# First-pass q and v of one sequence left in PSUM for VectorE, a new order of the work, and 26 products on ones at TensorE's start

### What is the reference?

```python
x = x + mamba(layernorm(x))            # conv over 4 tokens, silu, scan over 16 states, gate
x = x + ffn(layernorm(x))              # "a" in the kernel's plans
x = x + linear_attention(layernorm(x)) # "l": elu(q)+1, elu(k)+1, kv, its own layernorm
x = x + ffn(layernorm(x))              # "c"

def ffn(x):
    h = rmsnorm(x) * gamma1
    q = (h @ Wq + bq).reshape(b, t, 16, 8)
    k, v = split(((h @ Wdown + bdown) @ Wup + bup).reshape(b, t, 16, 16))
    att = softmax(einsum('bthd,btgd->bthg', q, k) / sqrt(8))   # heads against heads, for each token
    x = x + einsum('bthg,btgd->bthd', att, v).reshape(b, t, 128) @ Wo + bo
    gate = softmax(rmsnorm(x) * gamma2 @ Wg + bg)
    return x + einsum('btd,edf,bte->btf', rmsnorm(x) * gamma2, We, gate)   # 8 experts
```

### Which lines change?

VectorE's products of q with k and of the probabilities with v, in layer a of sequence 0, read q and v in PSUM. Both lie one after the other in the same bank, so that v waits for VectorE's products with q; the scores move to the other bank, and the sums there wait for the scores to be used. VectorE makes two of that pass's four qk products instead of four, and GpSimd the other two; VectorE's score reductions there go from two to three, its sums from one to two. GpSimd adds three pairs of weighed states instead of four. In the later layers tiles and experts are dealt out anew (in layer c VectorE gates three experts instead of seven). VectorE fills the tile of ones first, and TensorE begins with 26 bf16 products of that tile instead of two f32 products of loaded weights. The plans' full new order is longer; its lines are cut to those named here.

```diff
@@ -39,65 +39,66 @@
 POOL_PLAN = """
...
-m1.u:0 m0.w:10 m0.w:11 m0.w:12 m0.w:13 m0.y:12 m0.w:14 m0.w:15 m1.w:0 m1.w:1 m1.y:0 m1.w:2 m1.w:3 a0.rstd m1.w:4
-m1.w:5 m1.y:4 a0.rstd_ln m1.w:6 m1.w:7 m1.w:8 a0.pv:0 m1.w:9 m1.w:10 m1.w:11 a0.pv:1 a0.pv:2 m1.w:12 m1.w:13 m1.y:12
-m1.w:14 m1.w:15 a0.rstd2 a0.xx1 a0.share:0 a0.share:1 a0.share:2 a0.share:3 a1.rstd a1.rstd_ln a0.share:5 a0.share:7
...
+m1.w:4 m1.w:5 m1.w:6 a0.rstd_ln a0.qk:0 m1.w:7 m1.w:8 a0.qk:3 m1.w:9 m1.w:10 m1.w:11 a0.pv:0 a0.pv:1 a0.pv:3 m1.w:12
+m1.w:13 m1.w:14 m1.w:15 a0.rstd2 a0.xx1 a0.share:0 a1.rstd a1.rstd_ln a0.share:2 a0.share:3 a0.share:5 a0.share:7
...
 VECTOR_PLAN = """
...
-m1.scan:7 a0.qk:0 a0.qk:1 m1.scan:8 a0.shift:0 a0.qk:2 m1.scan:9 m1.bx:10 m1.scan:10 a0.shift:1 a0.score:2 m1.scan:11
-a0.qk:3 a0.shift:2 a0.score:3 m1.scan:12 a0.shift:3 m1.bx:13 m1.scan:13 a0.pv:3 a0.total a0.sum:3 a0.o m1.scan:14
...
+m1.scan:7 a0.qk:1 m1.scan:8 a0.qk:2 m1.scan:9 m1.bx:10 a0.shift:0 m1.scan:10 a0.score:1 a0.shift:1 m1.scan:11
+a0.score:2 a0.shift:2 a0.score:3 a0.shift:3 m1.scan:12 a0.pv:2 m1.bx:13 m1.scan:13 a0.sum:1 a0.sum:3 a0.total a0.o
...
-c0.gate c1.score:3 c1.shift:3 c1.pv:1 c1.pv:2 c1.total c1.sum:2 c1.sum:3 c1.o c0.gated:4 c0.gated:6 c0.gated:7
-c1.norm2 c1.logits c1.gate c1.gated:0 c1.gated:1 c1.gated:5 c0.y:0 c1.gated:7 c0.y:1 c1.y:0 c1.y:1
...
+c1.pv:2 c0.gate c1.pv:3 c1.sum:2 c1.sum:3 c1.total c1.o c1.norm2 c1.logits c1.gate c1.gated:0 c1.gated:1 c1.gated:6
...
 SCALAR_PLAN = """
...
-c0.gated:0 c0.gated:1 c1.prob:1 c1.prob:2 c1.prob:3 c0.gated:2 c0.gated:3 c0.gated:5 c1.oT c1.x1 c1.squares c1.x1T
...
+c1.prob:1 c1.prob:2 c1.prob:3 c0.gate c0.gated:0 c0.gated:1 c0.gated:2 c0.gated:3 c0.gated:4 c0.gated:5 c1.oT
...
 TENSOR_PLAN = """
...
-m1.but:3 m0.out m1.b:4 m1.y:1 m1.but:5 m1.y:2 m1.y:3 a0.turn m1.but:6 a0.lat a0.q m1.b:7 a0.v a0.k m1.y:5 m1.but:8
-m1.but:9 a0.score:0 m1.y:6 m1.y:7 m1.b:10 a0.score:1 m1.but:11 m1.y:8 m1.y:9 a0.sum:0 m1.b:13 m1.but:12 m1.y:10
...
+m1.but:3 m0.out m1.b:4 m1.y:1 m1.y:2 m1.but:5 m1.but:6 a0.turn m1.y:3 m1.y:4 m1.b:7 a0.lat a0.q a0.k m1.but:8 m1.but:9
+m1.y:5 m1.y:6 m1.b:10 a0.score:0 m1.but:11 m1.y:7 m1.y:8 m1.y:9 a0.v m1.b:13 m1.y:10 m1.but:12 m1.y:11 a0.sum:0
...
@@ -251,7 +252,7 @@
                 self.v_bank = (self.low if b == 0 else self.extra, self.extra)
                 self.sum_bank = (self.high if b == 0 else self.low, self.low)
                 ring = (self.extra + 1, self.high)
-                self.score_ring = ((self.low,) if b == 0 else ring, ring)
+                self.score_ring = ((self.high,) if b == 0 else ring, ring)
                 self.xin, self.xa, self.xb = (sb(name + n, [P, TILES, D]) for n in ("xin", "xa", "xb"))
                 self.xl, self.xo = self.xin, self.xa
                 arena = sb(name + "arena", [P, 26 * TOK])
@@ -696,12 +697,14 @@
         @block.vector
         def _(dve):
 
+            dve.memset(ones[:, :], 1.0).then_inc(s_ones.sem, 1)
             for s in seqs:
                 dve.memset(s.m_nT[:, 0:CONV - 1], 0.0)
                 dve.memset(s.dt_lo[96:P, :], 1.0)
                 dve.memset(s.latT[LAT:LAT + 1, :], 1.0)
             for h in range(HALVES):
-                dve.memset(d_a[:, :, h, 0:1], 0.0)
+                ins = dve.memset(d_a[:, :, h, 0:1], 0.0)
+            ins.then_inc(s_ones.sem, 1)
             for s in seqs:
                 for n, eps in enumerate((LN_EPS, RMS_EPS, RMS_EPS * LN_EPS / (1.0 + RMS_EPS))):
                     dve.memset(s.mv[:, :, 2 + n:3 + n], eps)
@@ -709,7 +712,6 @@
             dve.memset(minus_rest[0:32, :], 0.0)
             dve.memset(minus_rest[32:64, :], -1.0)
             dve.memset(minus_rest[64:96, :], -1.0)
-            dve.memset(ones[:, :], 1.0).then_inc(s_ones.sem, 1)
 
             def taps(b):
 
@@ -922,11 +924,12 @@
                 if step == "qk":
                     dve.wait_ge(*projected(Q_COPIED, b, p, "q"))
                     dve.wait_ge(s["k_ready"].sem, s["k_ready"].at(p))
-                    multiply_qk(dve, b, s, p, c, s.q if (b, p) == (0, 0) else by_tile(low)).then_inc(s["qk_by_vector"].sem, 1)
+                    multiply_qk(dve, b, s, p, c, by_tile(low)).then_inc(s["qk_by_vector"].sem, 1)
                 if step == "score":
 
                     dve.wait_ge(*qk_made(b, p, c))
-                    dve.wait_ge(*projected(V_COPIED, b, p, "v"))
+                    if s.v_bank[p] != low:
+                        dve.wait_ge(*projected(V_COPIED, b, p, "v"))
                     if c >= len(s.score_ring[p]):
                         dve.wait_ge(s["shifted"].sem, s["shifted"].at(p, c - len(s.score_ring[p]) + 1))
                     link(dve, s.steps, dve.tensor_reduce(
@@ -943,7 +946,7 @@
                 if step == "pv":
                     dve.wait_ge(s["prob_ready"].sem, s["prob_ready"].at(p, c + 1))
                     dve.wait_ge(*projected(V_COPIED, b, p, "v"))
-                    multiply_pv(dve, b, s, p, c, s.v if (b, p) == (0, 0) else by_tile(s.v_bank[p])).then_inc(s["pv_by_vector"].sem, 1)
+                    multiply_pv(dve, b, s, p, c, by_tile(s.v_bank[p])).then_inc(s["pv_by_vector"].sem, 1)
                 if step == "sum":
 
                     dve.wait_ge(*pv_made(b, p, c))
@@ -1084,7 +1087,7 @@
                     act.activation(s.z_t[:, h, :], bank[:, s.z_bank[h], :], ACT.Tanh, scale=0.5).then_inc(s_zt.sem, 1)
                 if step == "dt_low":
                     act.wait_ge(s_xp.sem, s_xp.at(b))
-                    act.wait_ge(s_ones.sem, 1)
+                    act.wait_ge(s_ones.sem, 2)
                     act.activation(s.dt_lo[96:96 + RANK, :], bank[96:96 + RANK, s.xp_bank, :], ACT.Copy) \
                         .then_inc(s_dtl.sem, 1)
                 if step == "bc":
@@ -1239,7 +1242,6 @@
 
         @block.tensor
         def _(pe):
-            pe.wait_ge(s_early.sem, 16)
             pe.wait_ge(s_ones.sem, 1)
 
             def mm(out, lhsT, rhs, start=True, stop=True):
@@ -1262,8 +1264,10 @@
                 mm(bank[:, b, :], ones[:, 0:P], row[name][:, None, :].broadcast_to([96, TILES, D]), start, False)
 
 
-            for _ in range(2):
-                mm(bank[:, bx_bank, :], ident, in_w[:, 0:TOK])
+            for _ in range(26):
+                mm(bank[:, bx_bank, :], ones[:, 0:P], ones[:, :])
+            pe.wait_ge(s_early.sem, 16)
+            pe.wait_ge(s_ones.sem, 2)
 
             def mamba(b, s, step, k):
                 low, high = s.low, s.high
@@ -1458,6 +1462,8 @@
                     pe.wait_ge(s["lat_ready"].sem, s["lat_ready"].at(p))
                     if s.v_bank[p] == low:
                         pe.wait_ge(*projected(Q_COPIED, b, p, "q"))
+                        if vector_qk(b, p):
+                            pe.wait_ge(s["qk_by_vector"].sem, vector_qk(b, p))
                     for c in range(TILES):
                         ins = mm(bank[:, s.v_bank[p], D * c:D * c + D], s.latT[:, P * c:P * c + P],
                                  up_w[:, 3 if by_vector(VECTOR_SUM, b, p, c) else 1, :])
@@ -1466,7 +1472,8 @@
                 if step == "score":
 
                     pe.wait_ge(*qk_made(b, p, c))
-                    pe.wait_ge(*projected(V_COPIED, b, p, "v"))
+                    if s.v_bank[p] != low:
+                        pe.wait_ge(*projected(V_COPIED, b, p, "v"))
                     if c >= len(s.score_ring[p]):
                         pe.wait_ge(s["shifted"].sem, s["shifted"].at(p, c - len(s.score_ring[p]) + 1))
                     for e in range(HD):
@@ -1478,6 +1485,8 @@
                     pe.wait_ge(*pv_made(b, p, c))
                     if s.sum_bank[p] == low and vector_qk(b, p):
                         pe.wait_ge(s["qk_by_vector"].sem, vector_qk(b, p))
+                    if s.sum_bank[p] == high:
+                        pe.wait_ge(s["shifted"].sem, s["shifted"].at(p))
                     for g in range(H):
                         ins = mm(bank[:, s.sum_bank[p], D * c:D * (c + 1)], ident, s.products[:, c, D * g:D * (g + 1)],
                                  g == 0, g == H - 1)
```

More of the change, by code:

```diff
@@ L41 @@
 POOL_PLAN = """
-m0.rstd m0.pick m1.rstd m1.taps:0 m1.taps:1 m0.w:0 m0.w:1 m0.w:2 m0.w:3 m0.w:4 m0.w:5 m0.w:6 m0.w:7 m0.w:8 m0.w:9
-m1.u:0 m0.w:10 m0.w:11 m0.w:12 m0.w:13 m0.y:12 m0.w:14 m0.w:15 m1.w:0 m1.w:1 m1.y:0 m1.w:2 m1.w:3 a0.rstd m1.w:4
-m1.w:5 m1.y:4 a0.rstd_ln m1.w:6 m1.w:7 m1.w:8 a0.pv:0 m1.w:9 m1.w:10 m1.w:11 a0.pv:1 a0.pv:2 m1.w:12 m1.w:13 m1.y:12
-m1.w:14 m1.w:15 a0.rstd2 a0.xx1 a0.share:0 a0.share:1 a0.share:2 a0.share:3 a1.rstd a1.rstd_ln a0.share:5 a0.share:7
-l0.xb l0.rstd a1.qk:2 a1.qk:3 a1.pv:0 a1.pv:2 a1.rstd2 a1.xx1 a1.share:0 a1.share:1 a1.share:2 a1.share:3 a1.share:5
@@ L47 @@
-a1.share:7 l1.xb l1.rstd l0.out_rstd c0.rstd c0.rstd_ln c0.qk:1 c0.qk:2 c0.pv:1 l1.out_rstd c1.rstd c1.rstd_ln c1.qk:2
-c1.qk:3 c0.rstd2 c1.pv:0 c0.xx1 c0.share:0 c1.pv:3 c0.share:1 c0.share:2 c0.share:3 c0.share:4 c0.share:5 c1.rstd2
```

(69 more changed lines are left out.)

### What did one profiled run look like?

One profiled execution on the slowest core, in us unless ns is written; L12 is line 12 of the kernel. 1 busy time (PEld: TensorE's weight loads), 2 busy tenths in 40 slices (PEclk: granted clock), 3 DMA queues, 4 the chain that ended last, 5 costly groups with the idle time before them and its releaser, 6 DMA issues. The chain is left out here.

```text
span 342.9 us, 4282 instructions; the slowest of 8 cores (337.9 to 343.1 us)
## 1 busy us (share of the span) xinstructions
PE 273.0 (80%) x1442; PEld 189.2 (55%) x1442; DVE 271.7 (79%) x402; ACT 182.7 (53%) x418; POOL 224.6 (66%) x135
## 2 busy tenths in 40 slices
PE   2884689789787889398889788969578988879793
PEld 1331334344335466365847566849346887669582
DVE  4537999999979699999964379985548999999543
ACT  2389898989677891572332754023266105443251
POOL 2421458669698994949995898407833840899475
PEclk9987699989999999879999999989969999999898
DMA  5804014222223321011000000000000000000002
GB/s 142 222 1 127 1 31 86 70 60 92 65 86 70 79 66 40 31 45 50 0 0 2 1 2 0 0 2 1 0 2 0 0 2 1 2 0 4 0 0 61
DMA packets 8341, 12.37 MB, mean 36 GB/s; under 512 B 950, under 2 KB 3638, under 8 KB 8192
## 3 DMA queue, kind: packets, MB, share of 16 engines
q1 hardware_dynamic: 8320, 12.11, 13.0%
HBM read 11.52 MB, written 0.59 MB: 35 GB/s over the span
## 5 line engine op out<-in xcount | busy, mean ns | idle before, releaser
L649 POOL TENSOR_TENSOR weighed<-hs,c_sb 128x1024 f32<-128x1024 f32 x32 | 83.3, 2616 | 27.2 <-DVE hs L844 18.3
L1246 PE MATMUL bank<-q_arena,early 128*128 128x128 f32 (+2 forms) x472 | 87.4, 338 | 7.8 <-DVE q_arena L532 2.7
L844 DVE TENSOR_TENSOR_SCAN hs<-d_a,bank 128x1024 f32<-128x1024 f32 x32 | 72.3, 2277 | 5.7 <-ACT d_a L1122 3.0
L1246 PEld LDWEIGHTS bank<-q_arena,early 128*128 128x128 f32 x472 | 64.9, 193 | 20.2 <-issue 4.8
L1246 PE MATMUL bank<-weighed,early 128*128 128x512 f32 x112 | 56.7, 637 | 2.8 <-POOL weighed L649 1.8
L1246 PEld LDWEIGHTS bank<-late,q_arena 128*128 128x128 f32 x388 | 47.5, 196 | 10.5 <-issue 6.1
L1246 PE MATMUL bank<-late,q_arena 128*128 128x128 f32 (+1 forms) x388 | 49.2, 279 | 3.6 <-ACT q_arena L1234 2.1
L1122 ACT ACTIVATE d_a<-q_arena,middle 128x511 f32<-128x511 f32 x64 | 41.8, 710 | 13.1 <-DVE hs L844 13.1
L691 POOL TENSOR_TENSOR q_arena<-q_arena 128x512 f32<-128x512 f32 x25 | 31.7, 1268 | 12.5 <-DVE q_arena L1008 10.1
L1246 PEld LDWEIGHTS bank<-weighed,early 128*128 128x128 f32 x112 | 20.8, 201 | 27.0 <-issue 20.0
L1140 ACT ACTIVATE b_u<-q_arena 128x256 f32<-128x256 f32 x80 | 33.6, 494 | 0.1
(11 more groups left out here) (168 smaller groups left out, 411.8 us busy)
## 6 DMA issues: line engine op xcount, KB each, us to landing
c_sb<-c_rows SPq DMA_DIRECT2D x32, 256.0 KB, 3.3
late<-in_late SPq DMA_DIRECT2D x1, 1061.0 KB
q_xin<-in_x SPq DMA_DIRECT2D x2, 256.0 KB, 6.1
out<-q_xa SPq DMA_DIRECT2D x4, 128.0 KB, 1.9
rows<-in_rows SPq DMA_DIRECT2D x1, 336.0 KB, 10.2
early<-in_early SPq DMA_DIRECT2D x1, 325.0 KB, 4.9
middle<-in_middle SPq DMA_DIRECT2D x1, 273.0 KB, 6.5
conv_in_w<-in_conv_w SPq DMA_DIRECT2D x1, 256.0 KB, 6.8
```

Of the source, the lines that this page charges most:

```text
L649: pool.tensor_tensor(weighed[:, k % 2, :, :], hs[:, k % 2, :, :], c_sb[:, k % C_SLOTS, None, :].broadcast_to([P, HALVES, TOK]), ALU.mult) \
L844: dve.tensor_tensor_scan(hs[:, k % 2, :, :].rearrange("p h t -> p (h t)"), d_a[:, k % 2, :, :].rearrange("p h t -> p (h t)"), input_of(g). ...
L1246: return pe.matmul(out, lhsT, rhs, start=start, stop=stop)
```

### How long did it take before?

| of the profiled execution | value |
|---|---|
| its own time | 345.74 us |
| span of the cores | 337.9 to 343.1 us |
| busy: TensorE, VectorE | 273.0 us (80%), 271.7 us (79%) |
| busy: GpSimd, ScalarE | 224.6 us (66%), 182.7 us (53%) |
| VectorE, tenths busy in 40 slices of 8.6 us | 4537999999979699999964379985548999999543 |
| GpSimd, tenths busy in the same slices | 2421458669698994949995898407833840899475 |

### Faster or slower?

The changed kernel takes 332.48 us (median of four runs, 332.41 to 334.16), the kernel before, run beside it, 347.50 us (346.64 to 347.74). Medians are over all executions, while the ratios and their intervals go by those in which no whole die was slowed, so a ratio can differ a little from that of the medians. The profiled execution took 332.49 us, its cores spans of 322.9 to 330.0 us.

A forecast was written before the change was run, and what follows sets the result against it. The prediction took VectorE to bound the kernel: first waiting for TensorE's half-paced convolution, then nearly saturated until the second sequence's last scan. Sum: 347.7 - 4.2 - 4.0 - 0.5 = 339.0 us, range 333.5 to 344.0.

The forecast's parts named there:

- Start: Up to the first convolution: products on ones bring TensorE to full pace; about ten passes save 0.42 us each, 4.2 us.
- Operands: First sequence's first-pass products on VectorE, from PSUM and two fewer: about 5.7 us less work, 4.0 us counted.
- Order between the gates: GpSimd takes two products, some 9 us, against idle stretches such as 4.43 us, and drops one addition of states.
- Later stages: Stages after the second sequence's last scan: only reordered, some gating moved from VectorE to ScalarE; 0.5 us gain.
- The slower side: GpSimd's two added products delay its weighing, scans wait, later order is worse: about 351 us; slower given 0.08.

### Why the direction was right and the size was not

The main cause of the measured outcome is that VectorE's products in the first sequence's layer a read q and v in PSUM. With both read from SBUF again, and all else as changed, the kernel took 340.65 us instead of 332.48: 8.2 of the 15.0 us (6.8 us between two kernels timed side by side, 340.55 and 333.72 us, both with the old start). The rest is the new order, mostly in the later layers. The 8.2 us hold for the new order; the PSUM operands in the old order were not tried.

The forecast added up three gains: 4.2 us at the start, 4.0 from the operands and 0.5 in the later stages. The second and third came, and larger; the first did not, which hid part of the error in the other two. In what follows, gate 0 and gate 1 are VectorE's gating of the first and of the second sequence's scan output.

- **Start: "About ten passes on the way to the convolution save 0.42 us each: 4.2 us."** TensorE made the first convolution at half pace, and the 26 products were to bring it to full pace. This term failed: nothing of it that is clear of the spread reached the time of the slowest core. With only the start changed in the old order, the kernel took 346.94 us against 346.74, ratio 0.9996 (0.9964 to 1.0028). The row of slow passes came from one core, where the eight passes took 5.55 us; six of the eight cores made them in 3.60 us already before, after two f32 products of loaded weights. Nor is the earlier first scan all the start's: with the eight passes at full pace in every core, it came at 37.1 to 38.0 us in the new order without the 26 products, and at 39.3 to 41.3 us in the old order with them. A core that does start at half pace can lose what the term said. With the two f32 products put back into the changed kernel, the four cores at half pace spanned 328.5 to 329.9 us and two at full pace 323.9 and 324.1. But the two others, at full pace too, ended at 330.0 and 330.1, with a granted clock of 0.81 over most of 17 to 175 us.
- **Start, what became of the lead.** The forecast carried the gain at the start unchanged to the end. In the changed kernel four cores kept their lead at the first scan (63.0 us from there to gate 0; before 62.5 to 63.0), while the four that ended last took 64.8 to 67.4. Of these four, two stood at a granted clock of 0.81, and two, cores 4 and 6, fell to 0.50 twice between 61 and 80 us, where the early ones fell once. That these falls cost the lead is read from the traces and was not tested. Core 4 had its first scan at 36.96 us and gate 0 at 104.33; core 5 at 36.58 and 99.56. These windows are theirs at 72 to 80 us (from:to length, then busy us and count of TensorE, its weight loads, VectorE, ScalarE, GpSimd, then the granted clock, DMA share, GB/s), core 4, then core 5:

```profile
72.00:80.00 8.00, 6.13 (x15) 3.64 (x16) 6.75 (x9) 5.87 (x12) 1.39 (x2) 0.57 0.15 33
```

```profile
72.00:80.00 8.00, 7.30 (x30) 4.18 (x29) 7.66 (x7) 7.19 (x17) 5.23 (x3) 0.86 0.05 18
```

- **Operands: two of VectorE's four products of q and k from PSUM, two given away, "about 5.7 us less" on VectorE, of which "I count 4.0".** Right place, too small: the sum priced VectorE's own durations only. A product of VectorE with both operands in SBUF also holds up GpSimd's work beside it (a product of 3.67 us became 5.78, two weighings of 4.68 became 6.69), and what GpSimd loses comes back as waits of the scans for the weighing. With only q read from SBUF, the stretch between the gates grew from 69.2 to 75.3 us: 1.3 us of VectorE's own lengthening, 2.3 of a scan's wait for GpSimd, and 2.4 of a second such wait that came through TensorE. That engine stood idle for 4.4 us instead of 1.8, its granted clock fell to 0.50, its next eight products took 5.34 us instead of 3.60, and GpSimd waited for them. The forecast had neither wait. With v in SBUF as well, the stretch took 77.5 to 79.2 us. The Trainium skill, "SBUF — State Buffer", section "SBUF: two separate sides", has it that of a VectorE operation with two SBUF inputs and a GpSimd operation that reads SBUF, the one that starts first holds the port they share for the whole instruction, while "the other fully blocks". The trace agrees: GpSimd's product, begun 0.04 us after one of VectorE's of 2.29 us, lost 2.1 us. The trace of before showed the price already: GpSimd's two weighings beside two of the products took 6.70 us, two others 4.66. GpSimd, then VectorE, slowest core before (start us, duration us):

```profile
116.79 4.66 POOL L649 TENSOR_TENSOR weighed<-hs,c_sb 128x1024 f32<-128x1024 f32 x2
...
125.09 6.70 POOL L649 TENSOR_TENSOR weighed<-hs,c_sb 128x1024 f32<-128x1024 f32 x2
```

```profile
127.12 6.83 DVE L532 TENSOR_TENSOR q_arena<-q_arena 128x2048 f32<-128x2048 f32 x2
```

- **Order between the gates: the two products moved to GpSimd hide in its idle time.** Only with the PSUM operands. The new order with q and v in SBUF needs 78.3 to 79.2 us between the gates, 2 to 3 us more than before (76.0 to 76.8); with PSUM it needs 69.2. So the order and the operands were one change, and the net gain there is 5.1 us between the slowest cores of the two traces and 6.8 to 7.6 in the cores with the higher granted clock.
- **Later stages: "I give them 0.5 us".** Too small by about 5 us. The second sequence's layer a fell from 46.6 to 48.2 us to 44.8 to 45.4 in every core, and did so in the runs without the PSUM operands as well. From its end to the last addition before a store the time fell from 93.7 to 96.4 us to 91.1; putting only the old order back from the second sequence's layer l on gave 93.7 to 97.8 there. VectorE lost 7.0 us of work in that stretch (75.1 to 68.1): by the plans four gatings of 0.69 us, a score reduction and a product with v of 2.3 us each. ScalarE took 4.5 us more. The trace of before had VectorE as the fullest engine after TensorE there. How the waits of that stretch divide was not tried.
- **The slower side, GpSimd's added products delaying the weighing and through it the scans,** did not come about: GpSimd's busy time between the gates fell, from 67.0 to 61.1 us. The delay is real where operands lie in SBUF, as the runs above show. The forecast's "about 351 us" for it comes to 352.5 by the two terms named (347.7 - 4.2 + 9).
- **What stays open.** The new order alone, timed, is 7.5 us faster than before, of which the slowest cores of the two traces show 4.9; the traced execution of before was one of the shorter (345.74 us). What the start is worth in the cores that need it is seen in one trace only (4.4 to 6.0 us between cores of one execution), beside differences in the granted clock.

### What carries over to other kernels?

Before pricing an operand's place on one engine, look at the other engine that works on the same memory: rows of the neighbour that take two lengths for the same shape (4.66 and 6.70 us) are the price, even where the engine's own instruction shows none. Then look at what the delay does to an engine further down: here a TensorE left idle for 4.4 us ran its next products at half clock. Before adding up a cost read from the slowest core's trace, look at the same row in the other cores; what only one core pays can be covered by what another pays elsewhere, as the half-paced start was by a lower granted clock in other cores. And cut the two traces at instants that both have: the lead at the first scan (5.5 us in the slowest cores) was 1.9 us at gate 0 and said nothing of the 13.0 us at the end.
